# A new order of the instructions on every engine for one layer of attention and gated feed-forward on eight cores

## The chip, the cores and the metric

The kernel runs on the 8 cores of one Trainium2 chip. Each core computes one of the 8 batch rows, with the same weights and no exchange with the others. The time is the device time of the slowest core. The kernel before takes 278.27 us (median of 3 runs, 278.09 to 279.49).

## The reference, cut to what matters

```python
x = x + layernorm(attention(layernorm(x)))      # x: 8 x 512 tokens x 256
x = x + layernorm(ffn(layernorm(x)))

# attention, 16 heads, complex q, k, v of 64 per head
q, k, v = complex projections of x with Wq, Wk, Wv (256 x 2048)
s  = real(rope(q) @ conj(rope(k)).T);  qn, kn = squared norms of q and k
E  = exp(clip(-mu * |i - j|, -30, 0));  V = variance(E)
maha   = max(qn + E*E*kn - 2*E*s, 0) / V
logits = coef * log1p(maha / nu) - 0.5 * 64 * log(V), causal
out    = softmax(logits) @ v, then [real, imag] @ Wo

# ffn: dim 256, hidden 768
h = silu(x @ wg.T) * (x @ wu.T);  y = h @ wd.T
```

So every score needs, behind its matmul, a decay factor (VectorE), a norm term (GpSimd), a Ln (ScalarE), a bias and minimum (VectorE) and an Exp (ScalarE).

## The kernel before

The 16 heads are worked off in 8 pairs, g = 0 to 7. For a pair, `project(g, z, r)` makes keys (K) and queries (Q) in two halves (line 694); `values(g, half)` the values (line 756); `norms_k` and `norm_q` (lines 706 and 715) the norms. The rotation is eight products on VectorE, `rotate(g, z, m)` (line 1440, m one of RC, RS, IS, IC), and four sums on GpSimd, `rotated` (line 530). ScalarE squares the projections (`square`, line 1143), GpSimd adds them (`sum_squares`, line 517).

The 512 query rows are cut into four score tiles n = 0 to 3 of 512, 384, 256 and 128 keys (causal), for both heads hh of the pair. The chain of one tile: `scores(g, n)` on TensorE (line 737, both heads, 8 matmuls); `decay` on VectorE in PSUM (line 1565); `decay_norm` on GpSimd (line 540); `distance` on VectorE, which frees the PSUM bank and so lets `scores(g, n + 1)` begin (line 1580); `log` on ScalarE (line 1160); `logits` on VectorE (line 1591, both inputs and the output in SBUF, with the third of three decay tables); `exp` on ScalarE (line 1168); `turn`, the transposition on TensorE (line 770); `keep_turned`, its copy on ScalarE (line 1175); `attend`, the product with the values (line 781); `keep_y` (line 1181); `out_project` (line 794); `add_output` on VectorE (line 1614).

Weights are loaded by the SP queue and split into a high and a low part, on ScalarE (`high_qk`, `high_v`, line 328) and GpSimd (`low_qk`, `low_v`, line 332). The decay tables of each pair are read from a vector in DRAM, which the kernel computes first: `store_decay` and `store_third` write it, `first_tables(g, k0, k1)` (line 387), `load_decay` (line 377) and `load_third` (line 381) read it. `load_rope` (line 399) copies the sines and cosines of a pair, 8 DMAs, out of tables that `rope_sines` computes on ScalarE. ScalarE's Ln, Exp and Sin stand in different tables of functions, and each change is an ACT_TABLE_LOAD.

The work of each engine stands in one list written out by hand: an opening (pair 0 and the start of pair 1), a loop over steps g = 1 to 6, a closing for pair 7, then the feed-forward part. Engines run their lists strictly in order and meet on semaphores; each `wait` holds all that stands behind it in its list. The SP queue too is one list: a load that waits for its buffer holds every later load. Step g starts, in this text, where TensorE begins `scores(g, 1)`. A pair's life lies over several steps: in the step of g, the kernel before turns and attends for pair g - 1 and still attends three tiles of pair g - 2.

The matmuls called `keep_busy` compute nothing that is used; they stand in the start and near the end of attention.

## Time and profile before

| | us |
|---|---|
| median of the runs | 278.27 |
| the profiled execution | 278.98 |
| its span, slowest core (core 4) | 277.1 |
| spans of the 8 cores | 272.8 to 277.1 |
| TensorE busy, of the span | 254.9 (92%) |
| VectorE busy | 218.8 (79%) |
| ScalarE busy | 225.6 (81%) |
| GpSimd busy | 174.6 (63%) |

The span counts from the first to the last instruction of a core; 1.9 us of the execution lie outside it. The two dies are alike (medians 274.0 and 274.7 us). In the views by stretch the columns are: the stretch, its length, then busy time and count of instructions of PE (TensorE's matmuls), PEld (its weight loads, which lie beside matmuls), DVE (VectorE), ACT (ScalarE) and POOL (GpSimd), the clock granted to TensorE as a share of 2.4 GHz, the mean busy share of the DMA engines, and GB/s. In a timeline the columns are start, duration, engine, line, instruction with what it writes and reads, count, and in brackets the idle time before it with what ended it.

### The profile page before, as it was taken

How to read it: one execution, taken by the hardware profiler on the slowest of the kernel's cores; microseconds unless marked ns; L12 is line 12 of the kernel's file. 1: busy time of each engine (PE TensorE's matmuls, PEld its weight loads, DVE VectorE, ACT ScalarE, POOL GpSimd, SP SyncE). 2: the span in 40 equal slices, each digit the busy share in tenths (PEclk: the TensorE clock that was granted, in tenths of full speed). 3: DMA queues.
4: the chain of work that ended last, by engine and by line, in shares of the span. 5: the costliest groups of instructions: out<-in, count | busy, mean ns of one | idle time of the engine just before them, and what ended most of it. 6: DMA issues, size and time to landing. Idle time of an engine off the chain costs nothing.

```text
span 277.1 us, 5024 instructions; the slowest of 8 cores (272.8 to 277.1 us)
## 1 busy us (share of the span) xinstructions
PE 254.9 (92%) x1538; PEld 194.1 (70%) x1538; DVE 218.8 (79%) x540; ACT 225.6 (81%) x454; POOL 174.6 (63%) x180
## 2 busy tenths in 40 slices
PE   5988999779899899999999999999989999999980
PEld 2366876576477578668667867865867999868980
DVE  3897676486799998988999998899997565685463
ACT  4768989677989989998988999998799888746640
POOL 4289889295879568786766877687694600023661
PEclk9979999968999999999999999999999999999996
DMA  6739347999333547656604778049240191000001
GB/s 146 198 51 162 108 65 83 202 221 138 91 117 76 77 95 172 117 191 54 172 4 114 151 141 239 4 47 199 45 78 14 34 310 39 2 1 2 0 9 67
DMA packets 14666, 27.98 MB, mean 101 GB/s; under 512 B 2112, under 2 KB 3376, under 8 KB 14640
## 3 DMA queue, kind: packets, MB, share of 16 engines
q1 hardware_dynamic: 13872, 25.30, 44.9%
q0 software_dynamic: 432, 2.36, 2.9%
q8 instruction: 12, 0.20, 0.3%
q14 instruction: 14, 0.11, 0.1%
q10 hardware_dynamic: 336, 0.01, 0.1%
HBM read 23.87 MB, written 0.65 MB: 88 GB/s over the span
## 4 chain that ended last, share of the span: by engine, by line
PE 53%; POOL 12%; DVE 10%; ACT 9%; issue 8%; DMA 6%; SPq 1%; POOLq 0%; DVEq 0%; ACTq 0%
PE pa L694 10%; PE ps L737 10%; PE py L781 8%; PE po L794 6%; PE pp L770 5%; DMA tabs<-vec_d 5%; PE pp L756 4%; POOL ek L540 3%; POOL wt L332 3%; PE pa L706 2%; DVE ps L1565 1%; DVE lg L1580 1%; POOL qk L530 1%; POOL sq L517 1%; DVE lg L1591 1%
## 5 line engine op out<-in xcount | busy, mean ns | idle before, releaser
L540 POOL TENSOR_TENSOR ek<-tabs,kn 128x512 f32<-128x512 f32 (+3 forms) x64 | 61.0, 971 | 16.5 <-DVE lg L1580 14.4
L1591 DVE CUSTOM_DVE_ANT_0 lg<-lg,tabs,nco 128x512 f32<-128x512 f32 (+1 forms) x64 | 53.8, 864 | 6.6 <-DMA tabs<-vec_d 4.5
L694 PE MATMUL pa<-xt,wt 128*128 128x512 f32 x168 | 46.4, 416 | 0.6 <-ACT kn L1151 0.6
L737 PE MATMUL ps<-qk 64*128 64x512 f32 (+3 forms) x256 | 43.3, 457 | 3.6 <-DVE lg L1580 3.6
L1440 DVE TENSOR_TENSOR rm<-pa,tabs 128x512 f32<-128x512 f32 x56 | 37.5, 678 | 3.0 <-ACT sq L1143 2.6
L1565 DVE TENSOR_TENSOR ps<-ps,tabs 128x512 f32<-128x512 f32 (+3 forms) x64 | 30.3, 492 | 10.3 <-PE ps L737 9.7
L332 POOL TENSOR_TENSOR wt<-w_raw,wt 128x512 fp32r<-128x512 f32 x24 | 30.9, 1291 | 10.8 <-ACT wt L328 10.6
L530 POOL TENSOR_TENSOR qk<-rm 128x512 f32<-128x512 f32 x28 | 36.6, 1329 | 0.6 <-DVE rm L1440 0.6
L517 POOL TENSOR_TENSOR sq<-sq 128x512 f32<-128x512 f32 x15 | 19.4, 1295 | 27.0 <-ACT sq L1143 27.0
L1160 ACT ACTIVATE lg<-lg,qb 128x512 f32<-128x512 f32 (+3 forms) x64 | 33.5, 555 | 3.1 <-DVE lg L1580 2.9
L1168 ACT ACTIVATE pr<-lg,nmax 128x512 f32<-128x512 f32 (+1 forms) x64 | 35.7, 558 | 0.2
L737 PEld LDWEIGHTS ps<-qk 64*128 64x128 f32 x256 | 20.9, 187 | 20.7 <-issue 11.5
L694 PEld LDWEIGHTS pa<-xt,wt 128*128 128x128 f32 x168 | 30.8, 197 | 6.5 <-issue 1.0
L1580 DVE CUSTOM_DVE_ANT_0 lg<-ps,ek,qb 128x512 f32<-128x512 f32 (+3 forms) x64 | 33.8, 543 | 0.5
L1175 ACT ACTIVATE pt<-pp 128x512 f32<-128x512 f32 (+1 forms) x64 | 27.6, 432 | 6.3 <-PE pp L770 5.7
L1614 DVE SCALAR_TENSOR_TENSOR acc<-po,rden,acc 128x256 f32<-128x256 f32 x52 | 22.6, 476 | 10.5 <-PE po L794 10.5
L794 PE MATMUL po<-wot,yt 128*128 128x256 f32 x112 | 29.0, 381 | 0.8 <-DVE acc L1614 0.8
L756 PEld LDWEIGHTS pp<-wt,xt 128*128 128x128 f32 x192 | 25.5, 200 | 4.9 <-issue 2.8
L770 PE MATMUL pp<-ident,pr 128*128 128x128 f32 x160 | 28.1, 277 | 0.0
L756 PE MATMUL pp<-wt,xt 128*128 128x256 f32 x192 | 27.7, 297 | 0.3 <-ACT pt L1175 0.3
L770 PEld LDWEIGHTS pp<-ident,pr 128*128 128x128 f32 x160 | 19.2, 141 | 8.6 <-ACT pr L1168 4.5
L556 POOL TENSOR_TENSOR f_rstd<-f_rstd,mhalf 128x2 f32<-128x2 f32 x6 | 4.2, 700 | 33.4 <-DVE f_rstd L1648 33.4
(205 smaller groups left out, 471.6 us busy)
## 6 DMA issues: line engine op xcount, KB each, us to landing
tabs<-vec_d SPq DMA_DIRECT2D x22, 512.0 KB, 8.8
w_raw<-wqkv SPq DMA_DIRECT2D x7, 512.0 KB, 5.4
w_raw<-wqkv SPq DMA_DIRECT2D x10, 256.0 KB, 7.2
wot<-wo SPq DMA_DIRECT2D x8, 256.0 KB, 5.0
tabs<-rope_w SPq DMA_DIRECT2D x28, 64.0 KB, 2.4
tabs<-vec_d SPq DMA_DIRECT2D x4, 256.0 KB, 9.8
tabs<-acc SPq DMA_DIRECT2D x12, 64.0 KB, 7.8
ffn_w<-wg POOLq DMA_DIRECT2D x1, 768.0 KB, 7.5
```

The costliest lines, as they stand in the source:

```text
L332: return pool.tensor_tensor(lo[:, which, :], raw[:, which, :], hi[:, which, :].bitcast(F32), ALU.subtract)
L530: pool.tensor_tensor(qk[:, g % 2, 2 * z + part, :], rm[:, (RC, RS)[part], :], rm[:, (IS, IC)[part], :], ALU.add if part else ALU.subtract) ...
L540: pool.tensor_tensor(ek[:, m % 4, 0:w], tab(g % 2, hh, E2_T, w), kn[:, hh, 0:w], ALU.mult).then_inc(ek_pool, 1)
L694: last = mm(pa[r][:, :], wproj(g, z, kt, a, r * P, (r + 1) * P), xt[:, kt, b, :], start=(n == 0), stop=(n == 3 * KT - 1))
L737: last = mm(ps[hh][:, 0:w], qk[row, g % 2, 2 * Q + part, TILES[n] * P:(TILES[n] + 1) * P], qk[row, g % 2, 2 * K + part, 0:w], start=(part ...
L756: last = mm(pp[half][:, jj * W2:(jj + 1) * W2], xt[:, kt, a, j * P:(j + 1) * P], wproj(g, 2, kt, b, 0, W2), start=(n == 0), stop=(n == 3 * ...
L770: last = pe.transpose(pp[i][:, j * P:(j + 1) * P], pr[:, hh, o:o + P], ident[:, :])
L794: last = mm(po[:, jj * D:(jj + 1) * D], yt[:, hh, j * P:(j + 1) * P], wot[:, g % 2, hh * D:(hh + 1) * D], start=True, stop=True)
L1168: act.activation(pr[:, hh, at(n)], lg[:, hh, at(n)], ACT.Exp, bias=nmax[:, q:q + 1], scale=-1.0, accum_out=den[:, q:q + 1]).then_inc(ex_ac ...
L1440: tt(rm[:, m, :], pa[r][:, :], ropet(g % 2, m in (IS, RS)), ALU.mult).then_inc(mul_dve, 1)
L1580: dve._custom_dve(bass.dve_ops.TENSOR_ADD_SAT, out=lg[:, hh, at(n)], in0=ps[hh][:, 0:w], in1=ek[:, m % 4, 0:w], s0=3e38, s1=qb[:, g % 2, 0 ...
L1591: dve.tensor_tensor_reduce(lg[:, hh, at(n)], lg[:, hh, at(n)], tab(g % 2, hh, T3_T, w), head_nco(g, hh, 0), 3e38, ALU.add, ALU.min, nmax[: ...
```

## The change

Nothing is added, removed or resized: every engine issues the same calls as before in another order, and so do the waits inside the calls. The table loads of ScalarE are not in the list; they follow from its order.

- TensorE, steps: `turn(g, 0, n)` and `attend(g, 0, 0)` move from step g + 1 to the end of step g; `attend(g, 1, 1..3)`, `turn(g, 1, 3)` and `out_project(g, 0, 1)` move from step g + 2 to step g + 1. `norm_q(g + 1)` stands behind `attend(g - 1, 1, 0)`.
- ScalarE, steps: the eight `log` of a pair stand in a row, and the eight `exp` behind them, with copies between them. Before, two of the `exp` of a pair stood in the next step, between its `log`.
- VectorE, steps: `bounds(g + 1)` and `logits(g, 1, 0)` stand ahead of `rotate(g + 1, Q, IC)`; three `logits` follow that rotation, where before two of them stood in the next step.
- GpSimd, steps: `low_qk` one step further ahead, sums of keys between the norm terms.
- Opening: the scores of pair 0 begin ahead of the values of pair 1; `rope_sines(3)` and `rope_sines(4)` of ScalarE move behind the `exp` of pair 0; the first `turn` and `attend` of pair 0 move ahead of the loop; `third_vector` on VectorE moves behind the rotations of the first queries.
- SP queue: `store_third` moves behind `load_weights(2)` and `load_v(2)`, and `first_tables(0, 2, 3)` moves ahead of `load_v(4)`; later loads are ordered anew.
- Closing: the same calls for pairs 6 and 7 in a new order, with less of pair 6 left over; `last_inverse(0)` behind `residual(0)`; in the feed-forward part `hidden_high(1, 5)` ahead of `f_last(0)`.

The diff, cut to its core:

```diff
@@ -422,47 +422,47 @@
             load_v(1)
+            load_wo(0)
             load_weights(1)
             store_decay()
             load_wo(1)
-            store_third()
             first_tables(0, 0, 2)
             load_weights(2)
             load_v(2)
+            store_third()
             load_v(3)
+            first_tables(0, 2, 3)
             load_v(4)
+            load_weights(3)
+            load_v(5)
+            first_tables(1, 0, 2)
+            load_rope(2)
+            load_rope(3)
             first_tables(1, 2, 3)
-            first_tables(0, 2, 3)
-            load_rope(2)
-            first_tables(1, 0, 2)
-            load_v(5)
-            load_weights(3)
+            load_decay(2)
+            load_weights(4)
+            load_third(2)
+            load_rope(4)
+            load_v(7)
+            load_decay(3)
+            load_weights(5)
+            load_weights(6)
+            load_wo(2)
+            load_third(3)
+            load_decay(4)
+            load_weights(7)
+            load_rope(5)
+            load_rope(6)
+            load_third(4)
             load_v(6)
-            load_decay(2)
-            load_rope(3)
-            load_weights(4)
-            load_wo(0)
-            load_rope(4)
-            load_third(2)
-            load_weights(5)
-            load_decay(3)
...
@@ -557,68 +557,71 @@
 
...
+            whole_turns(pool, 4)
             rotated(1, Q, 0)
+            low_qk(2, Q)
             rotated(1, Q, 1)
             decay_norm(1, 0, 0)
-            low_v(5)
             decay_norm(1, 0, 1)
+            low_qk(3, K)
             for g in range(1, G - 1):
                 decay_norm(g, 1, 0)
+                decay_norm(g, 1, 1)
                 if g >= 6:
                     low_v(g)
+                decay_norm(g, 2, 0)
                 sum_squares(g + 1, K)
-                decay_norm(g, 1, 1)
-                decay_norm(g, 2, 0)
                 decay_norm(g, 2, 1)
+                rotated(g + 1, K, 0)
                 decay_norm(g, 3, 0)
+                if g < 6:
+                    low_qk(g + 2, Q)
                 decay_norm(g, 3, 1)
-                low_qk(g + 1, Q)
-                rotated(g + 1, K, 0)
                 rotated(g + 1, K, 1)
                 sum_squares(g + 1, Q)
-                if g < 6:
-                    low_qk(g + 2, K)
                 rotated(g + 1, Q, 0)
                 rotated(g + 1, Q, 1)
+                if g < 5:
+                    low_qk(g + 3, K)
                 decay_norm(g + 1, 0, 0)
                 decay_norm(g + 1, 0, 1)
...
@@ -897,112 +900,103 @@
             first_project(K, 1, 0, 4)
             first_project(K, 0, 4, 6)
             first_project(K, 1, 4, 6)
+            first_project(Q, 0, 0, 6)
             values(0, 0)
-            first_project(Q, 0, 0, 6)
-            values(0, 1)
             first_project(Q, 1, 0, 6)
             norms_k(0)
+            values(0, 1)
+            project(1, K, 0)
+            first_norm_q()
+            scores(0, 0)
             values(1, 0)
-            first_norm_q()
+            project(1, K, 1)
             values(1, 1)
-            project(1, K, 0)
-            scores(0, 0)
+            scores(0, 1)
             values(2, 0)
-            project(1, K, 1)
             values(2, 1)
-            scores(0, 1)
+            norms_k(1)
+            scores(0, 2)
             values(3, 0)
-            scores(0, 2)
+            project(1, Q, 0)
+            scores(0, 3)
+            project(1, Q, 1)
             values(3, 1)
-            norms_k(1)
-            scores(0, 3)
-            project(1, Q, 0)
-            project(1, Q, 1)
             values(4, 0)
             norm_q(1)
             values(4, 1)
+            values(5, 0)
             project(2, K, 0)
+            values(5, 1)
+            turn(0, 0, 0, behind=5)
+            scores(1, 0)
+            turn(0, 0, 1, behind=5)
+            attend(0, 0, 0)
+            turn(0, 0, 2)
             project(2, K, 1)
-            scores(1, 0)
-            values(5, 0)
-            values(5, 1)
+            turn(0, 0, 3)
             for g in range(1, G - 1):
                 scores(g, 1)
+                attend(g - 1, 0, 1)
                 if g >= 2:
-                    attend(g - 2, 1, 1)
-                    turn(g - 2, 1, 3)
+                    out_project(g - 2, 1, 0)
                 norms_k(g + 1)
-                if g >= 2:
-                    attend(g - 2, 1, 2)
-                    out_project(g - 2, 0, 1)
-                if g >= 7:
-                    values(g - 1, 1, turned=counts(g - 2)[8] + 8)
+                attend(g - 1, 0, 2)
                 scores(g, 2)
-                turn(g - 1, 0, 0, behind=max(g - 1, EARLY - 1))
-                if g >= 2:
-                    attend(g - 2, 1, 3)
-                turn(g - 1, 0, 1, behind=max(g - 1, EARLY - 1))
                 project(g + 1, Q, 0)
-                turn(g - 1, 0, 2)
+                turn(g - 1, 1, 0)
+                attend(g - 1, 0, 3)
                 project(g + 1, Q, 1)
                 scores(g, 3)
-                attend(g - 1, 0, 0)
-                turn(g - 1, 0, 3)
-                if g >= 2:
-                    out_project(g - 2, 1, 0)
-                norm_q(g + 1)
-                attend(g - 1, 0, 1)
-                turn(g - 1, 1, 0)
-                attend(g - 1, 0, 2)
-                if g < 6:
-                    project(g + 2, K, 0)
-                attend(g - 1, 0, 3)
+                turn(g - 1, 1, 1)
                 if g >= 2:
                     out_project(g - 2, 1, 1)
-                scores(g + 1, 0)
-                turn(g - 1, 1, 1)
-                if g < 6:
-                    project(g + 2, K, 1)
+                attend(g - 1, 1, 0)
+                norm_q(g + 1)
                 turn(g - 1, 1, 2)
-                attend(g - 1, 1, 0)
+                attend(g - 1, 1, 1)
                 out_project(g - 1, 0, 0)
                 if g >= 6:
                     values(g, 0, turned=counts(g - 1)[8] + 7)
-            attend(5, 1, 1)
-            turn(5, 1, 3)
+                turn(g - 1, 1, 3)
+                if g < 6:
+                    project(g + 2, K, 0)
+                attend(g - 1, 1, 2)
+                scores(g + 1, 0)
+                turn(g, 0, 0, behind=max(g, EARLY - 1))
+                if g >= 6:
+                    values(g, 1, turned=counts(g - 1)[8] + 8)
+                attend(g - 1, 1, 3)
+                out_project(g - 1, 0, 1)
+                turn(g, 0, 1, behind=max(g, EARLY - 1))
+                if g < 6:
+                    project(g + 2, K, 1)
+                turn(g, 0, 2)
+                attend(g, 0, 0)
+                turn(g, 0, 3)
             scores(7, 1)
...
@@ -1224,187 +1218,182 @@
...
+            high_v(2)
+            keep_values(0, 1)
+            square(1, K, 0)
             rope_sines(2)
             act.preload_act_table_set("natural_log")
+            log(0, 0, 0)
             keep_values(1, 0)
+            square(1, K, 1)
             keep_values(1, 1)
-            high_v(2)
-            square(1, K, 0)
             high_v(3)
-            rope_sines(3)
+            log(0, 1, 0)
             keep_values(2, 0)
-            high_v(4)
-            log(0, 0, 0)
...
+            exp(0, 1, 2)
+            square(2, K, 0)
+            keep_turned(0, 0, 0)
+            exp(0, 1, 3)
+            keep_values(5, 1)
+            rope_sines(3)
+            keep_turned(0, 0, 1)
             square(2, K, 1)
-            exp(0, 1, 0)
-            keep_values(5, 0)
-            exp(0, 1, 1)
-            log(0, 1, 3)
-            keep_values(5, 1)
+            rope_sines(4)
+            keep_turned(0, 0, 2)
             for g in range(1, G - 1):
                 log(g, 0, 0)
                 log(g, 1, 0)
-                if g >= 2:
-                    keep_turned(g - 2, 1, 3)
+                keep_norm_k(g + 1, 0)
+                keep_turned(g - 1, 0, 3)
                 log(g, 0, 1)
-                if g >= 7:
-                    keep_values(g - 1, 0)
-                exp(g - 1, 1, 2)
-                if g >= 7:
-                    keep_values(g - 1, 1)
-                keep_norm_k(g + 1, 0)
                 keep_norm_k(g + 1, 1)
-                keep_turned(g - 1, 0, 0)
+                log(g, 1, 1)
+                square(g + 1, Q, 0)
+                log(g, 0, 2)
+                keep_turned(g - 1, 1, 0)
+                log(g, 1, 2)
+                square(g + 1, Q, 1)
+                keep_y(g - 1, 0)
+                keep_turned(g - 1, 1, 1)
+                log(g, 0, 3)
+                log(g, 1, 3)
+                exp(g, 0, 0)
+                keep_turned(g - 1, 1, 2)
+                exp(g, 0, 1)
+                keep_turned(g - 1, 1, 3)
+                if g >= 6:
+                    keep_values(g, 0)
+                if g < 5:
+                    high_qk(g + 3)
+                exp(g, 0, 2)
+                exp(g, 0, 3)
                 if g >= 5:
                     high_v(g + 1)
-                if g >= 2:
-                    keep_y(g - 2, 1)
-                if g < 6:
-                    high_qk(g + 2)
-                square(g + 1, Q, 0)
-                square(g + 1, Q, 1)
-                keep_turned(g - 1, 0, 1)
-                exp(g - 1, 1, 3)
-                log(g, 1, 1)
-                keep_turned(g - 1, 0, 2)
-                log(g, 0, 2)
-                log(g, 1, 2)
-                keep_turned(g - 1, 0, 3)
-                log(g, 0, 3)
-                exp(g, 0, 0)
                 if g < 6:
                     square(g + 2, K, 0)
-                exp(g, 0, 1)
-                keep_turned(g - 1, 1, 0)
-                exp(g, 0, 2)
-                keep_y(g - 1, 0)
-                exp(g, 0, 3)
-                keep_turned(g - 1, 1, 1)
+                keep_turned(g, 0, 0)
+                if g >= 6:
+                    keep_values(g, 1)
+                keep_y(g - 1, 1)
                 exp(g, 1, 0)
+                keep_turned(g, 0, 1)
+                exp(g, 1, 1)
                 if g < 6:
                     square(g + 2, K, 1)
-                exp(g, 1, 1)
-                keep_turned(g - 1, 1, 2)
-                log(g, 1, 3)
+                exp(g, 1, 2)
+                keep_turned(g, 0, 2)
+                exp(g, 1, 3)
             log(7, 0, 0)
...
@@ -1704,154 +1693,152 @@
...
             first_rotate(Q, RS)
+            first_imaginary(K)
+            keep_constants()
             first_rotate(Q, RC)
             first_rotate(Q, IS)
+            third_vector()
             first_rotate(Q, IC)
-            first_imaginary(K)
+            first_imaginary(Q)
             bounds(0)
-            first_imaginary(Q)
-            angles(dve, 3)
+            angles(dve, 2)
             decay(0, 0, 0)
+            distance(0, 0, 0)
             decay(0, 0, 1)
-            distance(0, 0, 0)
             distance(0, 0, 1)
             rotate(1, K, RC)
             rotate(1, K, RS)
+            logits(0, 0, 0)
             decay(0, 1, 0)
...
             for g in range(1, G - 1):
                 distance(g, 0, 0)
                 distance(g, 0, 1)
                 rotate(g + 1, K, IS)
                 if g >= 2:
-                    add_output(g - 2, 0, 0)
+                    add_output(g - 2, 0, 1)
                 rotate(g + 1, K, IC)
                 decay(g, 1, 0)
                 distance(g, 1, 0)
                 decay(g, 1, 1)
                 distance(g, 1, 1)
-                logits(g - 1, 1, 2)
                 if g >= 2:
-                    add_output(g - 2, 0, 1)
-                inverse(g - 1, 0)
+                    add_output(g - 2, 1, 0)
+                logits(g, 0, 0)
                 decay(g, 2, 0)
                 decay(g, 2, 1)
                 distance(g, 2, 0)
-                logits(g - 1, 1, 3)
                 distance(g, 2, 1)
-                logits(g, 0, 0)
                 logits(g, 0, 1)
                 rotate(g + 1, Q, RC)
+                logits(g, 0, 2)
+                rotate(g + 1, Q, RS)
                 decay(g, 3, 0)
-                rotate(g + 1, Q, RS)
+                inverse(g - 1, 1)
+                decay(g, 3, 1)
                 distance(g, 3, 0)
-                inverse(g - 1, 1)
+                distance(g, 3, 1)
                 rotate(g + 1, Q, IS)
-                decay(g, 3, 1)
+                logits(g, 0, 3)
+                if g >= 2:
+                    add_output(g - 2, 1, 1)
+                bounds(g + 1)
+                logits(g, 1, 0)
                 rotate(g + 1, Q, IC)
-                bounds(g + 1)
-                logits(g, 0, 2)
-                if g >= 2:
-                    add_output(g - 2, 1, 0)
-                distance(g, 3, 1)
-                logits(g, 0, 3)
-                logits(g, 1, 0)
                 logits(g, 1, 1)
+                add_output(g - 1, 0, 0)
+                logits(g, 1, 2)
                 if g < 6:
                     rotate(g + 2, K, RC)
-                if g >= 2:
-                    add_output(g - 2, 1, 1)
-                decay(g + 1, 0, 0)
+                logits(g, 1, 3)
                 if g < 6:
                     rotate(g + 2, K, RS)
+                inverse(g, 0)
+                decay(g + 1, 0, 0)
                 decay(g + 1, 0, 1)
...
```

## Rows read from the trace of the kernel before

**Rows 1.** Profile page: busy time by engine, and the group of the logits

```profile
PE 254.9 (92%) x1538; PEld 194.1 (70%) x1538; DVE 218.8 (79%) x540; ACT 225.6 (81%) x454; POOL 174.6 (63%) x180
...
L1591 DVE CUSTOM_DVE_ANT_0 lg<-lg,tabs,nco 128x512 f32<-128x512 f32 (+1 forms) x64 | 53.8, 864 | 6.6 <-DMA tabs<-vec_d 4.5
```

**Rows 2.** Busy time by stretch (columns as stated in the text above)

```profile
15.00:55.00 40.00, 36.81 (x213) 28.11 (x212) 27.57 (x46) 31.60 (x53) 32.68 (x31) 0.96 0.67 113
55.00:66.00 11.00, 9.10 (x36) 7.73 (x38) 8.18 (x20) 8.12 (x15) 7.81 (x6) 0.69 0.98 194
66.00:93.00 27.00, 24.38 (x151) 17.51 (x148) 24.27 (x51) 25.46 (x56) 22.59 (x21) 0.97 0.49 101
92.90:116.60 23.70, 23.66 (x146) 17.54 (x146) 21.53 (x53) 21.67 (x46) 16.80 (x16) 1.00 0.55 114
116.60:140.70 24.10, 23.68 (x145) 17.49 (x144) 22.36 (x53) 22.41 (x46) 18.31 (x18) 1.00 0.60 129
213.10:241.60 28.50, 28.50 (x209) 25.27 (x209) 16.54 (x49) 23.68 (x51) 4.50 (x6) 1.00 0.32 94
```

**Rows 3.** Waits of TensorE between 15 and 93 us: total, times, longest

```profile
PE ps L737 <- DVE lg L1580: 2.8, 3, 1.4
PE pa L715 <- DVE rm L1440: 2.6, 1, 2.6
```

**Rows 4.** Waits of TensorE between 93 and 241.5 us

```profile
PE ps L737 <- DVE lg L1580: 1.7, 3, 0.9
PE po L794 <- DVE acc L1614: 0.8, 1, 0.8
```

**Rows 5.** Timeline of the SP queue: start, duration, instruction

```profile
23.46 13.77 SPq L367 DMA_DIRECT2D w_raw<-wqkv  x2
37.27 1.86 SPq L387 DMA_DIRECT2D tabs<-vec_d  x4
```

**Rows 6.** All DMAs of line 387 (first tables), time to landing

```profile
DMA to landing us min/median/max: 6.8/9.7/13.5
```

**Rows 7.** Timeline of VectorE: logits behind a DMA, beside GpSimd, and with GpSimd idle

```profile
52.27 0.75 DVE L1591 CUSTOM_DVE_ANT_0 lg<-lg,tabs,nco 128x512 f32<-128x512 f32 x1 [4.48 <-DMA tabs<-vec_d]
...
85.88 1.75 DVE L1591 CUSTOM_DVE_ANT_0 lg<-lg,tabs,nco 128x512 f32<-128x512 f32 x1
...
102.01 0.74 DVE L1591 CUSTOM_DVE_ANT_0 lg<-lg,tabs,nco 128x512 f32<-128x512 f32 x1
...
236.59 0.35 DVE L1591 CUSTOM_DVE_ANT_0 lg<-lg,tabs,nco 128x128 f32<-128x128 f32 x1 [0.16 <-ACT lg L1160]
```

**Rows 8.** Timeline of GpSimd beside them

```profile
85.77 4.28 POOL L540 TENSOR_TENSOR ek<-tabs,kn 128x512 f32<-128x512 f32 x3
...
106.42 2.70 POOL L530 TENSOR_TENSOR qk<-rm 128x512 f32<-128x512 f32 x2
```

**Rows 9.** Timeline of TensorE: the same 12 projections of a pair twice

```profile
49.79 3.02 PE L694 MATMUL pa<-xt,wt 128*128 128x512 f32 x12 [0.43 <-ACT kn L1151]
...
60.90 4.45 PE L694 MATMUL pa<-xt,wt 128*128 128x512 f32 x12
```

**Rows 10.** Timeline of TensorE in the step of pair 2: norm, next pair's first score tile

```profile
105.80 0.95 PE L715 MATMUL pa<-heads,sq 128*128 128x2 f32 x8
...
110.82 1.99 PE L737 MATMUL ps<-qk 64*128 64x512 f32 x8
```

**Rows 11.** Groups of instructions by line and form, whole span

```profile
L1440 DVE TENSOR_TENSOR rm<-pa,tabs 128x512 f32<-128x512 f32 x56 | 37.5, 678 | 3.0 <-ACT sq L1143 2.6 <-issue 0.4
...
L1160 ACT ACT_TABLE_LOAD x16 | 20.5, 1283 | 0.3
L1168 ACT ACT_TABLE_LOAD x16 | 20.5, 1283 | 0.3
```

**Rows 12.** Timeline of ScalarE: table load ahead of four sines, and the one behind

```profile
55.06 1.28 ACT L1103 ACT_TABLE_LOAD   x1
...
58.79 1.28 ACT L1168 ACT_TABLE_LOAD   x1
```

246 lines of the change are left out of this document (108 added, 138 removed).

## The prediction

> **What bounds the kernel now.** I read four views in this order. The busy times come first [rows 1]: TensorE is busy 254.9 of 277.1 us, no other engine over 82%. Then the busy times by stretch [rows 2], since a share over the whole span hides where the limit lies. In the step of pair 2 (92.9 to 116.6) TensorE is busy 23.66 of 23.70 us, in the next one 23.68 of 24.10, and from 213.1 to 241.6 it never rests. So from 93 to 241.6 TensorE is the bound, and an order that only spares another engine gives nothing there. The opening is different: between 15 and 55 us 3.2 us are idle, between 55 and 66 1.9, between 66 and 93 2.6, together 7.7. The third view is TensorE's waits [rows 3, 4]: before 93 us 2.8 us for `distance` ahead of a score tile and 2.6 in one piece for the rotated queries; after 93 us 1.7 (0.9 of it at 92.9, already in the 7.7) and 0.8.
>
> The fourth view, the timelines, shows one cause. The SP queue stands from 23.46 on at a value load that waits for GpSimd's `low_v(2)`, and issues the four DMAs of the third tables only at 37.27 [rows 5]. The table of pair 0 lands just ahead of 52.27, and VectorE, with `logits(0, 0, 0)` next in its list, has been idle for 4.48 us [rows 7]. The rotation of pair 1's queries stands behind it, hence the 2.6 us of TensorE at 56.9. Then the granted clock is 0.69 on the mean between 55 and 66 us [rows 2], so part of that stretch ran at 1.2 instead of 2.4 GHz, and 12 projections take 4.45 us, where the same 12 took 3.02 just before [rows 9]: 1.4 us more. All that an order could win back ahead of the feed-forward part is 7.7 + 1.4 + (1.7 - 0.9) + 0.8 = 10.7 us. TensorE's work itself stays: the same calls are issued.
>
> **SP queue and third table.** The new list has `first_tables(0, 2, 3)` ahead of `load_v(4)`, no longer behind that value load's wait. Its own condition is new: `store_third` now waits for `third_vector`, which VectorE reaches after the rotations of the first queries. I lay the new list out with durations of the trace: rotations of the keys end at 23.2, `first_imaginary(K)`, the queries' products and `third_vector` end at 28.6. Store and landing of it give 31, the table DMAs are issued to 32.5, and with 6.8 to 9.7 us to landing [rows 6] the table is there at 38 to 42, at 13.5 at 46. VectorE now wants it early, ahead of `decay(0, 1, 0)`, at about 37.4 (`log(0, 0, 0)` ends then). I take 38 to 39: the rows' 9.7 belongs to a busier DMA system (share 0.98 between 55 and 66), and here the SP queue has nothing else outstanding but two weight loads. Everything behind that `logits` in VectorE's list, the second score tile's terms too, would wait if it is later; TensorE has then values of pair 2 to work on until 42.3, so cover lasts to about 40, and beyond it each us of lateness costs one.
>
> **Opening on TensorE.** By the same laying-out the first score tile begins at 31.0 rather than 34.9. It waits 0.6 us for `first_imaginary(Q)`, which now stands behind `third_vector`. The 4.48 us of VectorE, the 2.6 of TensorE and the slow clock behind it go: 2.6 + 1.4. What is late next are ScalarE's two sets of sines for later pairs. They move behind pair 0's `exp`, between the copies of turned tiles: one table load and eight activations. Four sines take 58.79 - 55.06 - 1.28 = 2.45 us [rows 12], so 1.28 + 4.9 = 6.2 us pass on ScalarE just before the first `log` of pair 1. TensorE meets this twice: `turn(0, 0, 3)` waits 0.8 us for a copy behind the first sines, and `project(2, Q, 0)` waits 1.8 us for `keep_norm_k(2, 0)`, which stands behind the second sines, a table load and two `log`. So the opening keeps 0.6 + 0.8 + 1.8 = 3.2 of its 7.7 + 1.4 = 9.1 us, a gain of 5.9. Bounds: 0 (the table at 46, which gives back the 4, and more behind the sines, where nothing else of ScalarE can pass) and 8 (ScalarE runs ahead and the sines are hidden). If the sines had no cover at all they would cost 6.2.
>
> **The third table of pair 1** stands behind `load_rope(3)`, which waits for the rotated queries of pair 1 (56) and issues 8 DMAs. It is issued at 62 and lands at 69 to 72, wanted at about 71. `first_tables(1, 0, 2)`, `load_decay` and `load_third` of later pairs come out 5 us or more ahead of need, but for `load_third(4)` behind two `load_rope`, which comes out even. I cost these at nothing; lateness up to 1.9 us is covered by the work between `logits(g, 0, 0)` and the fourth score tile.
>
> **The steps.** ScalarE loads 32 tables for `log` and `exp` now, 16 each of 1.28 us [rows 11]. In the new list each step has one change to Exp and one back. Counted through the lists that makes 17 and one load for the sines (two now), so 16 loads less, 20.5 us of ScalarE's 225.6. On the path that is worth nothing: TensorE has no rest in those steps. It gives slack: the first `exp` of a pair now needs its last score tile, and ends 14 us into the step, where its `turn` is wanted at 19.
>
> The tight places are on VectorE. `rotate(g + 1, Q, IC)` now stands behind `bounds(g + 1)`, which waits for `norm_q`, and behind `logits(g, 1, 0)`. Who waits: GpSimd's last sum of the queries, then `scores(g + 1, 0)`. Now 110.82 - 105.80 = 5.02 us lie between the start of the norm and that tile [rows 10]. In the new list one projection, one output, two attends and two short turns lie between, 4.7 us. The chain beside it: 0.95 norm, 0.25 bounds, 0.74 logits [rows 7], 0.68 product [rows 11], 1.35 sum [rows 8] = 3.97. So 0.7 us is left, and if the `logits` must first wait out one instruction of GpSimd (1.35), it is 0.6 too late. The second place is `distance(g + 1, 0, 1)` ahead of `scores(g + 1, 1)`: three `logits`, with GpSimd at work all the time, stand ahead of it; I find 0.5 us left. The bounds per step are therefore 0 and 1.1; I take 0.2, as now (0.4 in two of the steps), since both places come out with something left. For five steps 1.0, and the waits there now, 0.8 + 0.8, nearly cancel it: gain 0.6.
>
> How VectorE and GpSimd meet is in the rows. A 512-wide `logits` takes 0.74 us with GpSimd idle and 1.75 beside a run of GpSimd's multiplies [rows 7, 8]; three of these take 4.28 us there. The Trainium skill (SBUF — State Buffer, section "SBUF: two separate sides") states it as a lock: a VectorE instruction with two SBUF inputs and a GpSimd instruction never overlap, and the later one waits for the whole of the other. By that rule, the trace agrees with the 1.75, and it speaks against this change, which puts three `logits` beside GpSimd's busiest stretch.
>
> **Closing.** From `scores(7, 1)` on TensorE has now 28 us of work without rest [rows 2]; in the new list 5 us of it are done earlier, so 23 us remain. ScalarE is busy 23.7 us of the same stretch now; without what is done earlier and with one table load less it has 20. It fits, but the last `exp` come out just when TensorE wants them: 0.5 us lost, between 0 and 2. The move of `hidden_high(1, 5)` and of `last_inverse(0)` is worth 0.2 at most; I leave it out. Sum: 5.9 + 0.6 - 0.5 = 6.0, so a span of 271.1 and an execution of 273.0. The median before is 0.7 under its profiled execution, so the median comes to 278.3 - 6.0 = 272.3.
>
> **Rivals.** (a) The opening's gain is taken by new waits. The third table lands at 46 and the sines hold `project(2, Q, 0)` for 3 to 4 us. For it: 13.5 us to landing has been seen [rows 6], and the new chain is three DMAs deep behind VectorE. Against it: that one was issued into a jam. The opening then keeps 7 to 9 of its 9.1: 277.5. (b) Slower: VectorE becomes the bound of the steps, through GpSimd. It is busy 22.4 of 24.1 us now [rows 2]. The 64 `logits` take 53.8 us [rows 1], and at a mean free time of (0.74 + 0.35)/2 [rows 7] it would be 34.9, so 2.4 us per pair are waiting. VectorE has room for 23.7 - 22.4 = 1.3 more. If four `logits` per step wait out a whole GpSimd instruction, 4 x 1.35 = 5.4 us, it is 1.7 over, six times: 10 us, and 282 us. The point from which it turns slower than before is 2.4 + 1.3 + 1.0 = 4.7 us of waiting per step. Against it: my layout has about 3. (c) Everything fits and waits nearly vanish; the gain is 9 to 10: 269. The limit of 10.7 stands against it. (d) The change does its orders but TensorE's own sequence costs more, as more short groups alternate: 30 groups per step are the same as now, so at most 0.1 each in a few places; it lies in the range of the forecast.
>
> **How the numbers follow.** Forecast 272.3, with its own range 270 to 275 (opening 4 to 8, steps -1 to +1.5): 0.58. (a) 275 to 280, centre 277.5: 0.20. (b) over 279.7: 0.09. (c) under 270: 0.13. Of (a) half lies within 0.5% of 278.3 (276.9 to 279.7), which is what a measurement of this kernel can tell from no change. Faster by over 0.5%: 0.58 + 0.13 + 0.09 = 0.80; same 0.11; slower 0.09. The range reaches to both neighbours: 268.8 to 277.5.
>
> **What would show it.** Right, step by step: no wait of VectorE for the table over 1.5 us before `logits(0, 0, 0)`, no granted clock under 0.9 between 50 and 66 us; TensorE's wait for the norms of pair 2 at 1 to 2.5 us; 18 table loads; steps of 23.7 to 24.0 us with `scores(g, 1)` of pair 2 near 91; `logits` beside GpSimd at 55 us or less in total. Wrong: VectorE over 97% busy in a step, steps over 24.3, or a wait on `distance` in every step, which is (b); a DMA of the tables as releaser of several us, which is (a).

## The result and the profile after

Over 20 executions of each kernel, the changed one takes 277.73 us in the median and the one before 278.49. The ratio is 0.9966, with a 95% interval of 0.9951 to 0.998: 0.3% faster, where 2.2% were forecast, and outside the range. In some executions part of the chip runs at a lower clock whatever the kernel; ratios leave these out, and where too few others were left (three runs below) the spans of the undisturbed cores are given.

The profiled execution took 277.94 us. Its page, in the parts that answer to [rows 1, 11]: busy times, the slices with the granted clock, and one group of part 5.

```profile
span 276.1 us, 5007 instructions; the slowest of 8 cores (273.0 to 276.1 us)
...
PE 254.2 (92%) x1538; PEld 194.8 (71%) x1538; DVE 215.8 (78%) x540; ACT 204.6 (74%) x438; POOL 174.5 (63%) x180
...
PEclk9959979799989999999999999999999999999997
...
L1580 DVE CUSTOM_DVE_ANT_0 lg<-lg,tabs,nco 128x512 f32<-128x512 f32 (+1 forms) x64 | 46.7, 736 | 7.8 <-DMA tabs<-vec_d 7.8
```

ScalarE is busy 21 us less, and the `logits` (L1580) 46.7 us instead of 53.8. Neither shows in the span. The clock's low digits lie in the first third, but for the last slice. By stretch, against [rows 2]:

```profile
33.00:38.00 5.00, 5.00 (x21) 3.22 (x22) 4.83 (x6) 1.97 (x4) 5.00 (x4) 0.66 0.94 91
38.00:45.20 7.20, 7.20 (x51) 6.02 (x50) 2.01 (x4) 5.62 (x9) 4.02 (x5) 1.00 0.94 123
45.20:52.00 6.80, 3.98 (x17) 2.34 (x16) 4.25 (x9) 3.74 (x6) 3.71 (x6) 0.75 0.84 185
...
98.60:122.20 23.60, 23.60 (x146) 17.69 (x144) 20.56 (x53) 19.28 (x44) 17.84 (x17) 1.00 0.82 173
```

TensorE is busy in all 23.60 us of the step shown (the five steps take 23.57 to 24.20 us), and between 93 and 240 us the view of its waits is empty. In the first three rows the clock is low twice. TensorE's waits between 9.5 and 93 us, against [rows 3]:

```profile
PE pp L654 <- DVE xn L1446: 5.0, 3, 3.7
PE pa L709 <- DVE rm L1429: 2.8, 1, 2.8
PE pp L773 <- ACT pt L1169: 0.9, 1, 0.9
PE ps L740 <- DVE lg L1569: 0.8, 1, 0.8
```

An account by milestones follows, both slowest cores side by side. The last column is the change's lead after the TensorE work that its list has done by then is set against what the old list had done (the calls ahead of the tile, with the durations of the rows).

| TensorE begins | before | after | work done earlier | lead |
|---|---|---|---|---|
| first projection | 15.19 | 18.25 | 0 | -3.1 |
| `scores(2, 1)` | 92.94 | 98.70 | 4.65 | -1.1 |
| `scores(7, 1)` | 213.13 | 217.50 | 5.2 | +0.8 |
| feed-forward part | 241.2 | 240.9 | 0 | +0.3 |
| end | 277.1 | 276.1 | 0 | +1.0 |

So the steps gained 1.9 us, the closing gave back 0.5, and the feed-forward part gained 0.7. The opening, from which 5.9 us were forecast, lost 1.1. The 7.0 us in between are more than all that is missing. Three places in the opening differ from the forecast. The first two, A and B, hold these 7 us, as the experiments show; the third is a loss of about the size that was forecast, with another cause.

**A. The blocks of x.** TensorE, then VectorE, then GpSimd, 9 to 19 us:

```profile
15.72 0.69 PE L654 MATMUL pp<-ident,xn 128*128 128x128 f32 x2 [3.68 <-DVE xn L1446]
17.00 0.69 PE L654 MATMUL pp<-ident,xn 128*128 128x128 f32 x2 [0.59 <-DVE xn L1446]
```

```profile
10.82 0.73 DVE L1446 TENSOR_SCALAR xn<-xin,mv,rstd 128x256 f32<-128x256 f32 x2
11.47 0.15 DVE L1508 TENSOR_TENSOR hp<-hp 80x1 f32<-80x1 f32 x1
11.54 1.27 DVE L1509 TENSOR_TENSOR hp<-hp 80x1 f32<-80x1 f32 x1
...
14.43 2.51 DVE L1446 TENSOR_SCALAR xn<-xin,mv,rstd 128x256 f32<-128x256 f32 x2
```

```profile
11.52 1.27 POOL L332 TENSOR_TENSOR wt<-w_raw,wt 128x512 fp32r<-128x512 f32 x1 [1.97 <-ACT wt L328]
...
14.24 2.55 POOL L332 TENSOR_TENSOR wt<-w_raw,wt 128x512 fp32r<-128x512 f32 x2
```

The same two places before the change:

```profile
11.85 1.37 DVE L1457 TENSOR_SCALAR xn<-xin,mv,rstd 128x256 f32<-128x256 f32 x4
...
14.63 1.28 POOL L332 TENSOR_TENSOR wt<-w_raw,wt 128x512 fp32r<-128x512 f32 x1 [5.98 <-ACT wt L328]
```

`head_constants` now stands between the second and the third block of x. At 11.54 an instruction on 80 single numbers takes 1.27 us, exactly as long as the GpSimd instruction of 11.52; its neighbour takes 0.15. The last two blocks take 2.51 us beside two more of GpSimd's. Before the change all four took 1.37, and GpSimd rested until 14.63. The Trainium skill (SBUF — State Buffer, section "SBUF: two separate sides") says that whoever of the two starts first keeps the shared ports for its whole instruction; the 1.27 beside 1.27 agrees. The page names as the condition that the VectorE instruction has two SBUF inputs, against a GpSimd instruction that reads SBUF, or runs in a two-port mode. GpSimd's instructions here (`wt<-w_raw,wt`) read SBUF.

**B. The third table.** The SP queue, then VectorE, then TensorE:

```profile
31.22 0.55 SPq L417 DMA_DIRECT2D vec_d<-lg  x1
31.82 0.58 SPq L367 DMA_DIRECT2D w_raw<-wqkv  x1
33.09 0.80 SPq L387 DMA_DIRECT2D tabs<-vec_d  x2
```

```profile
28.66 1.30 DVE L1531 SCALAR_TENSOR_TENSOR lg<-lg,hp 80x128 f32<-80x128 f32 x1
30.00 1.19 DVE L1533 TENSOR_SCALAR lg<-lg,hp 80x128 f32<-80x128 f32 x1
...
45.22 0.75 DVE L1580 CUSTOM_DVE_ANT_0 lg<-lg,tabs,nco 128x512 f32<-128x512 f32 x1 [5.09 <-DMA tabs<-vec_d]
```

```profile
48.32 2.08 PE L709 MATMUL pa<-sq,heads 64*128 64x512 f32 x4 [2.82 <-DVE rm L1429]
50.16 1.61 PE L740 MATMUL ps<-qk 64*128 64x256 f32 x8
```

`third_vector` is the two instructions at 28.66 and 30.00. The store waits on the SP queue until `third_vector` is done at 31.2, the tables are asked for at 33.09, and land 11.7 us later in the chain that ended last ("33.46 11.73 DMA tabs<-vec_d" there). VectorE is idle for 5.09 us, TensorE for 2.82. Then the clock is at its lower level for a time: the tile at 50.16 takes 1.61 us, where 1.14 is usual.

The lower clock from 33 to 38 us stands on cores 2, 4 and 6 alone (0.66, the others 1.00); on core 2 the first score tile takes 2.60 us instead of 1.99. It probably cost little, since the wait for the rotation follows and ends with the table: on cores 0 and 3, which had the full clock, that wait is 3.1 and 4.2 us instead of 2.8.

**C. The first tiles of pair 1.** TensorE waits 0.89 us for a copy of ScalarE and 0.84 for `distance`:

```profile
73.73 0.30 PE L773 MATMUL pp<-ident,pr 128*128 128x128 f32 x1 [0.89 <-ACT pt L1169]
74.86 2.65 PE L740 MATMUL ps<-qk 64*128 64x384 f32 x8 [0.84 <-DVE lg L1569]
```

Just ahead of that `distance`, VectorE makes the angles of the fifth rotary table, and takes 3.3 us for it where 1.4 are usual:

```profile
67.76 1.66 DVE L347 SCALAR_TENSOR_TENSOR rope_w<-tokens,om,rope_w 128x512 f32<-128x512 f32 x1
69.45 1.65 DVE L349 SCALAR_TENSOR_TENSOR rope_w<-rope_w 128x512 f32<-128x512 f32 x1
```

### The profile page after: what moved, and what is told of

It is laid out like the page before. It is cut to its first block, busy times and chain, and to the rows that moved or that the text cites. A ratio compares the mean times of both kernels' runs of the same rounds, so it can differ in the third digit from the quotient of the medians.

```text
span 276.1 us, 5007 instructions; the slowest of 8 cores (273.0 to 276.1 us)
## 1 busy us (share of the span) xinstructions
PE 254.2 (92%) x1538; PEld 194.8 (71%) x1538; DVE 215.8 (78%) x540; ACT 204.6 (74%) x438; POOL 174.5 (63%) x180
## 4 chain that ended last, share of the span: by engine, by line
PE 70%; DVE 14%; DMA 7%; issue 4%; ACT 3%; POOL 1%; SPq 0%; POOLq 0%; DVEq 0%; ACTq 0%
PE ps L740 13%; PE pa L697 12%; PE py L784 12%; PE po L797 9%; PE pp L773 6%; DMA tabs<-vec_d 4%; PE pa L709 3%; PE pp L759 3%; DVE lg L1580 2%; DMA xin<-x 2%; PE pa L718 2%; PE ps L873 1%; PE pa L873 1%; PE pa L671 1%; DVE lg L1569 1%
## 5 line engine op out<-in xcount | busy, mean ns | idle before, releaser
L540 POOL TENSOR_TENSOR ek<-tabs,kn 128x512 f32<-128x512 f32 (+3 forms) x64 | 57.4, 913 | 7.2 <-DVE lg L1569 6.7
L1580 DVE CUSTOM_DVE_ANT_0 lg<-lg,tabs,nco 128x512 f32<-128x512 f32 (+1 forms) x64 | 46.7, 736 | 7.8 <-DMA tabs<-vec_d 7.8
L740 PE MATMUL ps<-qk 64*128 64x512 f32 (+3 forms) x256 | 45.4, 475 | 1.8 <-DVE lg L1569 0.8
L530 POOL TENSOR_TENSOR qk<-rm 128x512 f32<-128x512 f32 x28 | 39.0, 1393 | 11.9 <-DVE rm L1429 11.9
L697 PE MATMUL pa<-xt,wt 128*128 128x512 f32 x168 | 45.5, 406 | 0.0
L1154 ACT ACTIVATE lg<-lg,qb 128x512 f32<-128x512 f32 (+3 forms) x64 | 34.4, 557 | 4.9 <-DVE lg L1569 4.8
L697 PEld LDWEIGHTS pa<-xt,wt 128*128 128x128 f32 x168 | 29.5, 189 | 7.3 <-issue 2.0
L332 POOL TENSOR_TENSOR wt<-w_raw,wt 128x512 fp32r<-128x512 f32 x24 | 33.0, 1378 | 2.6 <-ACT wt L328 2.5
L740 PEld LDWEIGHTS ps<-qk 64*128 64x128 f32 x256 | 21.9, 193 | 15.2 <-issue 8.8
L784 PEld LDWEIGHTS py<-pt,early_v 128*128 128x128 f32 x160 | 20.8, 191 | 6.0 <-issue 5.6
```

Of the source, the lines that this page charges most:

```text
L530: pool.tensor_tensor(qk[:, g % 2, 2 * z + part, :], rm[:, (RC, RS)[part], :], rm[:, (IS, IC)[part], :], ALU.add if part else ALU.subtract) ...
L540: pool.tensor_tensor(ek[:, m % 4, 0:w], tab(g % 2, hh, E2_T, w), kn[:, hh, 0:w], ALU.mult).then_inc(ek_pool, 1)
L697: last = mm(pa[r][:, :], wproj(g, z, kt, a, r * P, (r + 1) * P), xt[:, kt, b, :], start=(n == 0), stop=(n == 3 * KT - 1))
L740: last = mm(ps[hh][:, 0:w], qk[row, g % 2, 2 * Q + part, TILES[n] * P:(TILES[n] + 1) * P], qk[row, g % 2, 2 * K + part, 0:w], start=(part ...
L784: last = mm(py[:, I * P:(I + 1) * P], values_at(g)[:, (j * HH + hh) * P:(j * HH + hh + 1) * P], pt[:, i, j * P:(j + 1) * P], start=(j == 0 ...
L1580: dve.tensor_tensor_reduce(lg[:, hh, at(n)], lg[:, hh, at(n)], tab(g % 2, hh, T3_T, w), head_nco(g, hh, 0), 3e38, ALU.add, ALU.min, nmax[: ...
```

## The experiments

Edits are to the changed kernel, where nothing else is said.

**x_order**, VectorE turns all of x before it works out the constants:

```diff
             x_normal(1)
-            head_constants()
             x_normal(2)
             x_normal(3)
+            head_constants()
```

> The changed kernel with one edit on VectorE: the normalization of token tiles 2 and 3 stands again ahead of the head constants, as in the kernel before. In the changed kernel TensorE waits 3.7 us for them at 15.7 and its first projection starts at 18.25 instead of 15.19 us. Theory A (order): VectorE spends 11.5 to 14.4 us on the constants first; with the edit the first projection starts at 16 to 16.8 and the time falls by 1.5 to 2.2 us, to 275.5 to 276.2 (ratio to the kernel before 0.990 to 0.993). Theory B (GpSimd): the four normalizations themselves meet GpSimd, which now works through this stretch and did not before; then the edit moves the first projection by under 1 us and the ratio stays at 0.994 to 0.998.

Ratio to before 0.9889 (0.9855 to 0.9922), 274.53 us. The wait for x shrinks to 0.7 us, but on the slowest core another stands in its place:

```profile
PE po L679 <- DVE spread L1524: 3.5, 1, 3.5
PE pa L709 <- DVE rm L1429: 2.8, 1, 2.8
```

`spread_constants` needs the end of the constants, which now are the ones held up by GpSimd. The first projection begins at 17.01 on this core and at 14.5 to 15.7 on six of the eight.

**pool_order**, GpSimd takes the K weights ahead of the V weights:

```diff
             x_power()
-            low_v(0)
-            whole_turns(pool, 1)
             low_qk(0, K)
+            whole_turns(pool, 1)
+            low_v(0)
```

> The changed kernel with one edit on GpSimd: the low parts of the first keys stand again ahead of those of the first values, as in the kernel before, so GpSimd rests between 9 and 12 us. VectorE's order stays that of the changed kernel. Theory B: VectorE's tiny constants (one took 1.27 us, one 0.56, where 0.15 is usual) and the two late normalizations (2.51 us together, 1.37 us for four before) were held up by GpSimd; with the edit the constants take 1.4 us instead of 2.9 and the first projection starts 2 to 3 us sooner, ratio 0.986 to 0.991. Theory A: the order on VectorE is at fault and this gains under 1 us, ratio 0.993 to 0.998.

Ratio 0.9906 (0.9872 to 0.994), 275.46 us. On the slowest core the wait for x is 1.8 us, the first projection begins at 15.58, and the wait for the third table's rotation is still there, at 4.1. The instruction that took 1.27 us (L1509) takes 0.15 again, and the last two blocks of x 1.37 instead of 2.51. On the other cores 1.7 to 3.5 us of the wait for x are left. x_order and pool_order, two different ways out of A, give 0.8% and 0.6% against the changed kernel's 0.9966. Each of the two theories gave the other's edit under 1 us, and both edits gained about 2: it takes VectorE's order and GpSimd's together to make A, and A is worth about 2 us.

**third_early**, and the same kernel again as **third_early_again**:

```diff
             x_normal(3)
+            third_vector()
             angles(dve, 0)
...
-            third_vector()
             first_rotate(Q, IC)
...
             load_wo(1)
+            store_third()
             first_tables(0, 0, 2)
```

> The changed kernel with the third decay vector computed ahead of the first rotation angles on VectorE, and its store ahead of the first tables in the SP queue, both as early as in the kernel before. The table of pair 0, issued at 33.1 and landed at 45.2 us in the changed kernel, is then issued once the load of the third value weights is (27 to 28 us) and lands at 36 to 40. Theory: VectorE's 5.1 us and TensorE's 2.8 us for the rotated keys go, with the slow clock behind them (2 to 3 us in all): ratio 0.985 to 0.990. Rival: the two vector instructions on VectorE and the store push the angles and the first tables back by 1 to 2 us, which eats most of it: ratio 0.992 to 0.998.

> The same edits as third_early: in the changed kernel VectorE makes the third vector right behind the turned blocks of x, and the SP queue stores it ahead of the first tables. That run left a single undisturbed execution, 271.33 us, and no ratio. Theory (the third table came late because VectorE made its vector late, and this is the largest of the three losses): 271 to 273 us, ratio to before 0.973 to 0.98. Rival (the one execution was a lucky one, and the table is worth what it was worth in the kernel before, 0.9% of the time): 275 us, ratio 0.988.

One undisturbed execution in each: 271.33 us beside a before of 277.63, and 275.48 beside 278.06 and 278.34, so 2.3% and 1.0% off. The undisturbed cores say more. In third_early 28 of them span 267.3 to 270.5 us, median 269.1, where the kernel before has 274.1 on the same chip. In third_early_again cores 0 to 3 have a median of 268.9 us over six executions, beside 274.1 before. The changed kernel's median is 274.3, so each of the two runs is 5 us shorter. TensorE's waits between 9.5 and 93 us on core 7 of third_early (span 268.8 us):

```profile
PE pp L654 <- DVE xn L1446: 4.6, 3, 3.7
PE ps L740 <- DVE lg L1569: 0.9, 1, 0.9
PE pp L773 <- ACT pt L1169: 0.9, 1, 0.9
```

The wait for the rotation is gone and so is VectorE's for the table, which is asked for at 25.70. A and C stand untouched, and `scores(2, 1)` begins at 91.80, where it begins at 96.85 on the same core of the changed kernel. B is the largest of the three, about 5 us.

**vector_alone**, the same with the SP queue left as the change has it:

> The changed kernel in which VectorE makes the third vector right behind the turned blocks of x; the SP queue stays as the change has it, with the store behind the weights of pair 2 and their V. Theory (SP's place for the store was never what held it up; it waited there for VectorE until 31.2 us): the same as third_early_again within 0.3%, with the third tables asked for at 23 to 26 us. Rival (behind the store the two tables of pair 0 and the weights of pair 2 are still on their way, and the third tables land 8 to 12 us later all the same, beyond 38 us, where the logits want them): some of the 5 us wait stays, 273 to 275 us.

Undisturbed executions of 274.69 and 275.57 us beside 275.48 of third_early_again on the same chip, and medians of cores 0 to 3 of 269.4 and 268.9 us. The tables are asked for at 26.04 (core 0), and no wait for the rotation is left on any core. What made the table late was VectorE's place for `third_vector`, not the place of the store in the queue.

**opening_three**, x_order, pool_order and the early third vector together:

> The changed kernel with three edits of its opening together: VectorE turns all four blocks of x before it works out the heads' constants; GpSimd takes the low half of the K weights ahead of that of the V weights; VectorE makes the third vector right behind the constants, and the SP queue stores it ahead of the first tables. Theory (the opening loses its gain to three waits that were not in the forecast, which lie one behind the other): the gains of the single edits add up in part. x_order and pool_order bear on the same stretch, the first projection, and together give 3 us at most; third_early gives 6 us beyond them at most. Time about 268 to 270 us, ratio to before 0.965 to 0.972; scores(2,1) near 90.5 instead of 98.7. Rival (the cores share something, DMA or clock, that gives back what is won early, or the steps from pair 2 on take longer when they start earlier): the time stays at 271 to 273, ratio 0.975 to 0.98, and the steps behind 93 us take longer than 23.6 us.

Ratio 0.9712 (0.9662 to 0.9761), 270.97 us; 2.5% against the changed kernel, and 1.8%, the 5 us of B, against x_order. `scores(2, 1)` begins at 92.91. On the slowest core:

```profile
PE po L679 <- DVE spread L1524: 2.3, 1, 2.3
PE pa L671 <- DVE xt L1418: 1.3, 1, 1.3
PE pp L773 <- ACT pt L1169: 0.9, 1, 0.9
PE ps L740 <- DVE lg L1569: 0.8, 1, 0.8
```

The median falls between the 268 to 270 of the theory and the rival's 271 to 273. The rival's mechanism did not occur: the steps are as short as before (full-width tiles at 86.37, 109.96, 133.52, so 23.6 apart), and there is no wait after 93 us. A is gone only in part, as these rows show. This kernel beats both.

**opening_four**, opening_three with the first projection brought forward:

```diff
-            spread_constants()
             first_project(K, 0, 0, 4)
             first_project(K, 1, 0, 4)
+            spread_constants()
...
             first_high(K)
+            x_high(0)
+            x_high(1)
             high_v(1)
...
             head_constants()
             third_vector()
-            angles(dve, 0)
             x_low(0)
             x_low(1)
+            angles(dve, 0)
```

> The kernel of opening_three with the first projection brought forward: TensorE spreads the heads' constants behind the first eight products of the projection instead of ahead of them, ScalarE rounds the turned x ahead of the V weights of pair 1 and of the logarithms of the decay, and VectorE takes the low half of x ahead of the first angles. Theory (in opening_three TensorE waits for nothing between 19.8 and 31.3 us, and VectorE waits 6.4 us for its scores, so that TensorE's start is what the opening hangs on): the waits of 2.3 and 1.3 us go, the time falls by 2 to 3.5 us to 267.5 to 269. Rival (VectorE and ScalarE have as much to do before the first rotation, so the scores start no earlier and the wait moves behind the projections): 270 to 271.5, no change from opening_three.

Ratio 0.9729 (0.9678 to 0.9779): not to be told from opening_three. On the slowest core the projection begins at 13.31 instead of 14.90 and the first tile at 30.03 instead of 31.34, with waits of 0.7, 0.6, 0.9 and a new one of 1.1 for a rotation of VectorE at 24.2. Some of each theory: the tile came 1.3 us earlier, and nothing of that can be seen in the time.

**opening_and_turns**, opening_three with the angles of the fifth rotary table in another place:

```diff
-            angles(dve, 4)
...
             logits(0, 0, 2)
+            angles(dve, 4)
             rotate(1, Q, IS)
```

(GpSimd's `whole_turns(pool, 4)` moves ahead of `sum_squares(1, Q)`.)

> The kernel of opening_three, in which also the angles of the fifth rotary table are made earlier: GpSimd rounds the turns of that table in the stretch in which it waits for the squares of pair 1, and VectorE makes the angles between two rotations of pair 1's queries instead of at the end of pair 0. Theory (the scores of pair 1 wait 0.8 us for VectorE, because those two instructions take 1.66 us each beside GpSimd where 0.7 is usual, and the clock falls behind the waits): the wait of the scores goes, 0.8 to 1.4 us off, ratio to opening_three about 0.996. Rival (VectorE has no slack between 56 and 71 us, and the two instructions cost as much at any place): no change within 0.2 us, the wait moves to an earlier tile of scores or transposes.

Ratio 0.9808 (0.9781 to 0.9835), 1% slower than opening_three. The wait for `distance` is gone, but others took its place:

```profile
PE pp L773 <- ACT pt L1169: 1.1, 1, 1.1
PE pa L697 <- ACT kn L1145: 0.9, 1, 0.9
...
PE pp L773 <- ACT early_v L1149: 0.8, 1, 0.8
```

The first of the two instructions takes 1.74 us at its new place too. The rival holds: VectorE has no slack there. The 1% is more than these rows add up to. That this core began its first projection only at 17.90 does not explain it: core 7 began at 15.03, and its span is 270.6 us beside 270.7; one core of opening_three begins at 18.29 too.

**sines_later**, the sines of the fourth and fifth table moved into steps 1 and 2, between the last `log` and the first `exp`:

```diff
                 log(g, 1, 3)
+                if g < 3:
+                    rope_sines(g + 2)
                 exp(g, 0, 0)
```

> The changed kernel with the two sets of sines for later pairs taken out of the opening of ScalarE and put into steps 1 and 2, between the last Ln and the first Exp of the pair. This adds three table loads in all, 3.8 us of ScalarE. Theory: TensorE's waits of 0.9 us for a turned tile and 0.8 us for a distance, and the slow clock behind them (about 1.6 us), go; ScalarE has room in the steps, so nothing comes back: ratio 0.985 to 0.990. Rival 1: the wait of 0.8 us is not from the sines but from VectorE, busy with angles and rotations in that stretch; then only 0.9 us and little of the clock goes, ratio 0.992 to 0.995. Rival 2: 3.7 us more between Ln and Exp in steps 1 and 2 hold up a turn there and give 1 to 2 us back, ratio 0.996 and more.

Slower: 1.0164 (1.0103 to 1.0224), which is 2.0% against the changed kernel. On core 3 TensorE's wait for the copy is gone, and the one for `distance` has grown to 1.9 us:

```profile
70.69 0.27 PE L773 MATMUL pp<-ident,pr 128*128 128x128 f32 x1
72.86 2.23 PE L740 MATMUL ps<-qk 64*128 64x384 f32 x8 [1.90 <-DVE lg L1569]
```

The tile begins 3.64 us behind the start of the projection ahead of it (69.22), exactly as in the changed kernel (71.22 and 74.86). So the loss at C is VectorE's alone, and the sines, which stand there between the copies, cost nothing. In the steps they cost: TensorE waits 1.9 us at 91.7 and 1.4 at 117.4 for a copy of ScalarE.

**more_table_loads**, two loads more in each step:

```diff
+                if g > 1:
+                    act.preload_act_table_set("trig_and_small")
                 log(g, 0, 0)
...
+                act.preload_act_table_set("trig_and_small")
                 exp(g, 0, 0)
```

> The changed kernel with two more loads of ScalarE's tables in each of the steps 1 to 6 (another set is loaded ahead of the exponentials and ahead of the logarithms), so that a step has four loads instead of two and ScalarE is busy 2.6 us longer in it. The forecast's step (the 16 loads that the change removes were off the path, and the slack of ScalarE in a step is over 2.6 us): no change, ratio to the changed kernel 0.998 to 1.002. Rival (ScalarE's order had become tight, as sines_later's 3.7 us between logarithms and exponentials showed, and part of the change's worth lies in the loads that it spares): 0.5 to 1.5 us for each step, 280 to 286 us.

Ratio to before 0.9992 (0.996 to 1.0024), beside 0.9966 (0.9951 to 0.998) for the changed kernel. The profile shows 30 loads instead of 18, 15.4 us more of ScalarE. That is 0.3% apart, with overlapping intervals, and between 93 and 240 us the slowest core's TensorE waits once, 0.6 us for a copy. So the loads are off the path to within 0.3%, and the rival's 280 to 286 is excluded.

**before_third_soon**, the kernel before with one edit of the SP queue:

```diff
             first_tables(0, 0, 2)
+            first_tables(0, 2, 3)
             load_weights(2)
...
             first_tables(1, 2, 3)
-            first_tables(0, 2, 3)
```

> The kernel before with one edit of the SP queue: the third tables of pair 0 are asked for right behind its first two tables, instead of behind the weights of pair 2, three loads of V and the third tables of pair 1. Nothing else moves. The forecast's step (with the third table in time, the 2.6 us for which TensorE waits and the 1.4 us of the slow clock behind it go): time 274.5, ratio 0.986, with VectorE's idle stretch of 4.5 us at 47.8 gone. Rival (the tables come no sooner for being asked for sooner, as transfers of that form take 8 to 12 us and the weights then come late): 277 to 279, ratio 0.995 to 1.0, a wait for the weights of pair 2 or none at all in place of the old one.

Ratio 0.9914 (0.9891 to 0.9936), 276.01 us: 2.4 us, not 4. Yet the slowest core shows all that was priced: no wait for the rotation, the clock at 1.00 from 55 to 66, and `scores(2, 1)` at 88.97 instead of 92.94. The spans of the eight cores resolve it. First the kernel before, by core:

```profile
core 0: 273.2 us, clock 0.983
core 1: 272.8 us, clock 0.977
core 2: 275.0 us, clock 0.977
core 3: 274.8 us, clock 0.982
core 4: 277.1 us, clock 0.971
core 5: 276.0 us, clock 0.968
core 6: 273.5 us, clock 0.975
core 7: 273.3 us, clock 0.975
```

Then its stretch from 55 to 66 us on cores 1, 2, 4 and 5, with TensorE's busy time, its clock, the DMA share and GB/s:

```profile
55.00:66.00 11.00, 10.37 (x66) 1.00 0.76 184
...
55.00:66.00 11.00, 9.58 (x47) 0.84 0.88 192
...
55.00:66.00 11.00, 9.10 (x36) 0.69 0.98 194
...
55.00:66.00 11.00, 9.23 (x44) 0.84 0.84 196
```

TensorE's wait for the rotation is 2.6 us on core 4, 2.8 and 2.3 on cores 5 and 2, 0.8 to 1.8 on four others, and absent on core 1. The clock fell on the three with the long wait and on no other. They are the three longest spans. So [rows 2, 3, 9] are the case of the slowest core. Without that loss the time is set by the next core, here at 274.8 (core 3) or below; this is read from the spans of one execution. After the edit all eight lie between 272.3 and 274.2 us.

In the changed kernel, by contrast, A and B stand on all eight cores: the wait for x is 3.4 to 5.0 us on each, and the one for the rotation 2.2 to 4.2.

## Why the prediction was wrong

The term that failed is the opening, forecast at a gain of 5.9 us and measured at a loss of 1.1. Two of its steps are at fault, each told below: the landing of the third table, and the start of TensorE's work.

**What bounds the kernel.** Right for 93 to 241 us: TensorE's work stays, and only its waits could go. The opening's 9.1 us were read off the one core that had the most of them. before_third_soon puts the third table's part, 2.6 + 1.4 = 4.0, at 2.4 us (1.8 to 3.0). This term was mis-sized: the sum should have gone by how far the next core lies behind.

**SP queue and third table.** The issue at 32.5 was right (33.09), although `third_vector` ended at 31.2 and not at 28.6. The step that failed is "I take 38 to 39", justified by an SP queue with "nothing else outstanding but two weight loads". It took the shortest time of [rows 6], 6.8 us, and set aside their median and their longest. The table landed at 45.2, close to the range's own bad end of 46. The DMA share was 0.94 at only 91 and 123 GB/s from 33 to 45 us, so the engines were occupied at a low rate. The forecast's price beyond 40, 1 us for each us, gives 5.2, and was about right: TensorE waited 2.8, lost 1.3 or so to the slow clock, and the runs without B are about 5 us shorter. The two DMAs took 10.0 in the median, the later one 11.7. The deeper mistake is to have accepted the new condition on `third_vector` without a look at what an earlier place would give: third_early and vector_alone show that this place is all of B.

**Opening on TensorE.** "By the same laying-out the first score tile begins at 31.0" failed: it began at 32.98. The layout gave `head_constants` and the blocks of x the durations they have beside a resting GpSimd. In the new list GpSimd starts 3 us earlier and stands beside them. The forecast applied the lock that it cites to the steps, where VectorE had room, and not to the opening, where TensorE waits for every instruction of this chain. pool_order, which moves nothing but GpSimd's work, shows it by an intervention. The two waits for ScalarE's sines: 0.8 for `turn(0, 0, 3)` came in that size (0.89), but it cost nothing of its own, as sines_later shows; 1.8 for `project(2, Q, 0)` did not occur. What holds that stretch is VectorE's angles ahead of `distance`, for which the forecast had no term: 0.89 + 0.84 of waiting and a slow tile, near the 2.6 that it gave to the sines. That the sizes agree is luck.

**The third table of pair 1** was issued at 68.39, not 62, and no wait followed, since its `logits` came at 79.8 in a kernel that ran later. Costed at nothing: right in size.

**The steps.** 16 loads less: right (34 to 18), and worth nothing on the path: right, by more_table_loads. The gain of 0.6 was 1.9: every wait went, as the slack of 0.7 and 0.5 held and VectorE's `logits` met GpSimd less (46.7 us, where up to 55 was allowed). That ScalarE's slack is not large is shown by sines_later, where 3.7 us in the wrong place cost 2.0%.

**Closing** -0.5: right. **Feed-forward part**, "0.2 at most": 0.7, not tested.

**The rivals.** (a) had the right time, 277.5, and half the right mechanism: the late third table. The sines that it added did not hold up anything for 3 to 4 us; the other half was A, which no rival named. (b), VectorE as the bound, is refuted by the steps. (c) and (d) did not occur.

So the new orders can give what was forecast, and more: opening_three, without A's worst and without B, stands at 270.97 us beside its before of 278.49, 7.5 us off where 6.0 were forecast. Against before_third_soon, that is 2.0% from the rest of the change once its opening is mended (0.9712 against 0.9914).

## What to carry to other kernels

When an order is laid out anew, look up for each VectorE instruction of the chain that starts the kernel what GpSimd does beside it in the new order, tiny instructions above all: each can last as long as the one it meets. A DMA's time to landing belongs in the sum at the row for its own kind, and a transfer needed early is to be asked for as soon as its source exists, with the instruction that makes the source moved too. On eight cores the slowest one's stall is worth only the distance to the next core: read the same wait on all of them before pricing it.
